# A fused message-passing kernel: the strip sums split into three bf16 parts on POOL and summed by node in three bf16 matmuls

## The chip, the cores and the metric

One core of one Trainium2 chip runs the whole program. The metric is the device time of one execution in microseconds (us). The engines are named as in the profile: PE (TensorE; PEld its weight loads), DVE (VectorE), ACT (ScalarE), POOL (GpSimd) and SP (SyncE, which here only issues DMAs).

## What is computed

A graph layer with 6,250 nodes and 106,250 edges, the edges sorted by the node that they lead to:

```python
h = _leaky(edge_attr @ Wm1.T + bm1)          # 5 -> 128, per edge
h = _leaky(h @ Wm2.T + bm2)                  # 128 -> 128, per edge
msg = h @ Wm3.T + bm3
aggr = jax.ops.segment_sum(msg, dst, num_segments=x.shape[0])
cat = jnp.concatenate([x, aggr], axis=-1)
nrm = (cat - mu) * jax.lax.rsqrt(var + 1e-05) * ln_g + ln_b
u = _leaky(nrm @ Wu1.T + bu1)                # 256 -> 214, per node
u = _leaky(u @ Wu2.T + bu2)                  # 214 -> 172
x = _layernorm(x + (u @ Wu3.T + bu3))        # 172 -> 128
```

Everything is float32.

## The kernel before

**Two stages.** In the edge stage every edge goes through the first two layers, and the second layer's outputs are summed by node into `accT` (feature by node, in SBUF). Wm3 is linear, so it is applied later, to the sums. In the node stage (12 groups of 4 tiles of 128 nodes, and a first one of one tile) the normalisation and the three upper layers run. The change lies in the edge stage.

**Turns and pieces.** The edge stage takes 1,024 edges in a *turn*; 8 turns are a *piece* of 8,192 edges, and there are 13 pieces, 104 turns. Input attributes are float32; POOL takes each piece apart into three bf16 parts (`split_piece`, L530 to L540: round to bf16, subtract, round, subtract; 128x384 elements a step), SP stores the parts to DRAM (`store_parts`) and loads them back as matmul operands, two turns to a chunk (`load_chunk`). An SP loop, `feed`, sets the order of these DMAs for a piece.

**One step.** The engines run a software pipeline, and at step s the PE does in this order: `layer2` of turn s-2 (8 float32 matmuls at L862, 8 bf16 ones at L867), `layer1` of turn s (L853), `strip_sums` of turn s-3 (L882) and `node_sums` of turn s-4 (L893, L895). Each float32 matmul has two records in the trace. The engines' programs are written out by hand, and each engine takes its instructions in the order in which they stand.

**The sums by node.** A turn's 1,024 sorted edges are cut into 4 strips of 256, and a strip's edges go to at most 32 neighbouring nodes. `strip_sums` multiplies the one-hot of each edge's place in its strip with `h2`, so that `ps[:, 4, 0:129]` holds 4x32 rows of sums, with a count in the last column. ACT copies them to `d_sb` (`take_strips`, L424), and signals `d_ready`. DVE makes `oh2` (L672), which says for each of the 128 rows which of the turn's 96 nodes it is, and two more one-hots, `ohp` and `cq`, for the counts (L673, L675). `node_sums` then multiplies `d_sb` with `oh2` in one float32 matmul (L893), and DVE adds the result to `accT` at a column read from a register (`add_turn`, L687). Around this:

- `take_strips` of turn i waits for `l2_done` of turn i-1, the end of the node sums before it.
- `strip_sums` waits for `acc_done` of the turn two before, that is for L687 of the step before.
- DVE's order in a step is L664 (the strips' one-hot), L653 twice (`h2`), L672, L673, L675, L687. DVE's queue waits for `d_ready` ahead of L675 and then loads the column for L687.

The program has a second branch (`general`) for data whose strips are wider, which does not run here. The line numbers below and in the rows are those of this kernel.

Of the kernel before, what the change touches and what calls it, by code (L numbers as in the profile page):

```python
# [14 lines left out]
P = 128  # L15
# [33 lines left out]
def gnn_kernel(nc, ea, dst_t, dst_g, x, wm1, wm1t, bm1, wm2t, bm2, wm3t, bm3, ln_g, ln_b,  # L49
               wu1t, bu1, wu2t, bu2, wu3t, bu3, out):  # L50
    ctx = ExitStack()
    with ctx:
# [68 lines left out]
        h2 = sb("h2", [P, 2, TT, WH])  # L121
        onehot = sb("onehot", [P, 2, TT, SW])
        d_sb = sb("d_sb", [P, 2, WH])
        oh2 = sb("oh2", [P, 2, TW])
        ohp = sb("ohp", [P, 2, P], BF16)
        cq = sb("cq", [P, 2, NT], BF16)
        accT = sb("accT", [P, NB * WIN])
# [60 lines left out]
        onehot_ready = sem("onehot_ready")  # L188
        s3_done = sem("s3_done")
        d_ready = sem("d_ready")  # L190
        pick_ready = sem("pick_ready")
        l2_done = sem("l2_done")
        cnt_done = sem("cnt_done")
# [74 lines left out]
        def _(sp):  # L268
# [62 lines left out]
            with sp.If(general < 1):  # L331
                def feed(q, store, load):
                    sp.wait_ge(parts_out, 48 * (q + 1))
                    load_chunk(q, 0, True)
                    load_chunk(q, 1, True)
                    if store:
                        store_parts(q + 1)
                    if load:
                        load_piece(q + 2)
                    load_chunk(q, 2, True)  # L340
                    load_chunk(q, 3, True)

                store_parts(1)
                load_piece(2)
                load_late()
                feed(1, True, True)
                load_x(0)
                with sp.Fori(2, PIECES - 2) as q:
                    feed(q, True, True)
                feed(PIECES - 2, True, False)  # L350
                load_x(1)
                feed(PIECES - 1, False, False)
                load_x(2)
# [166 lines left out]
        @block.gpsimd  # L520
        def _(pool):
            pool.memset(b2row[:, :], 0.0).then_inc(b2row_zero, 1)
            pool.iota(iota[:, :], pattern=[[1, WIN]], base=0, channel_multiplier=0,
                      allow_small_or_imprecise_dtypes=True).then_inc(consts, 1)
            pool.iota(pidx[:, :], pattern=[[0, 1]], base=0, channel_multiplier=1,
                      allow_small_or_imprecise_dtypes=True).then_inc(consts, 1)
            pool.memset(zero_pc[:, :], 0.0).then_inc(split_step, 1)

            def split_piece(q, first):
                pool.wait_ge(split_step, 3 * q + 1)  # L530
                pool.wait_ge(ea_in, 16 * (q + 1))
                if not first:
                    pool.wait_ge(parts_out, 48 * q)
                pool.tensor_tensor(ea_part[:, 0, :], ea_sb[:, :], zero_pc[:, :], ALU.add).then_inc(split_step, 1)  # L534
                pool.wait_ge(split_step, 3 * q + 2)
                pool.tensor_tensor(ea_sb[:, :], ea_sb[:, :], ea_part[:, 0, :], ALU.subtract).then_inc(split_step, 1)
                pool.wait_ge(split_step, 3 * q + 3)
                pool.tensor_tensor(ea_part[:, 1, :], ea_sb[:, :], zero_pc[:, :], ALU.add).then_inc(split_step, 1)
                pool.wait_ge(split_step, 3 * q + 4)
                pool.tensor_tensor(ea_part[:, 2, :], ea_sb[:, :], ea_part[:, 1, :], ALU.subtract).then_inc(parts_ready, 1)  # L540

            split_piece(0, True)
            pool.memset(h2[:, :, :, D:W], 1.0).then_inc(ones_ready, 1)
            pool.memset(half[:, :], -0.5).then_inc(consts, 1)
            pool.memset(eps[:, :], EPS).then_inc(consts, 1)
            pool.memset(ident[:, :], 0.0).then_inc(pool_ident, 1)
            pool.wait_ge(pool_ident, 1)
            pool.affine_select(out=ident[:, :], in_=ident[:, :], compare_op=ALU.not_equal, fill=1.0,
                               base=0, pattern=[[-1, P]], channel_multiplier=1).then_inc(pool_ident, 1)
            pool.wait_ge(wsplit, 6)  # L550
            for n in range(NB):
                pool.memset(accT[:, n * WIN:(n + 1) * WIN], 0.0).then_inc(acc_zero, 1)
            pool.memset(x_sb[:, NT - 1, :], 0.0).then_inc(x_zero, 1)

            with pool.Fori(1, PIECES) as q:
                split_piece(q, False)

            pool.wait_ge(late_in, 16 * N_LATE)
            pool.wait_ge(consts, 4)

            def add_bu3(s, par):
                nt, t0 = tiles_of(s), from_tile(s)
                if s >= 2:
                    pool.wait_ge(y_ready, s - 1)
                pool.tensor_tensor(xb[:, par, 0:nt, :], x_sb[:, t0:t0 + nt, :],
                                   bu3b[:, :].unsqueeze(1).to_broadcast([P, nt, D]), ALU.add).then_inc(xb_ready, 1)

            def scales(n, ready, step, used, used_per, mv_, r, m, done):
                nt, b = tiles_of(n), n % 2
                pool.wait_ge(ready, n + 1)  # L570
                if n >= 2:
                    pool.wait_ge(used, (n - 1) * used_per)
                pool.tensor_tensor(r[:, b, 0:nt], mv_[:, 0:nt, 1], eps[:, 0:nt], ALU.add).then_inc(step, 1)
                pool.tensor_scalar(m[:, b, 0:nt], mv_[:, 0:nt, 0], -1.0, None, ALU.mult).then_inc(step, 1)
                pool.wait_ge(step, 3 * n + 2)
                pool.tensor_tensor(r[:, b, 0:nt], r[:, b, 0:nt], half[:, 0:nt], ALU.pow).then_inc(step, 1)  # L576
                pool.wait_ge(step, 3 * n + 3)
                pool.tensor_tensor(m[:, b, 0:nt], m[:, b, 0:nt], r[:, b, 0:nt], ALU.mult).then_inc(done, 1)

            def pool_step(s, par, has):  # L580
                if has(-1):
                    scales(s - 1, ystats_ready, yrstd_step, out_ready, 1, ymv, yrstd, ymrs, yrstd_ready)
                if has(2):
                    scales(s + 2, stats_ready, rstd_step, nrm_ready, 2, mv, rstd, mrs, rstd_ready)
                if has(0):
                    add_bu3(s, par)

            node_steps(pool_step, -2, SUPERS)
# [247 lines left out]
        def _(pe):  # L836
# [5 lines left out]
            with pe.If(general < 1):  # L842
# [42 lines left out]
                                last.then_inc(s3_done, 1)  # L885

                def node_sums(i, j, has):
                    pe.wait_ge(d_ready, i + 1)
                    pe.wait_ge(pick_ready, i + 1)
                    if not has(3):  # L890

                        pe.wait_ge(acc_done, i)
                    pe.matmul(ps[:, 4, BY_NODE:BY_NODE + TW], d_sb[:, j % 2, 0:D], oh2[:, j % 2, :], start=True, stop=True)\  # L893
                        .then_inc(l2_done, 1)
                    pe.matmul(ps[:, 7, 0:NT], ohp[:, j % 2, :], cq[:, j % 2, :], start=not has(5), stop=True,  # L895
                              skip_group_check=True).then_inc(cnt_done, 1)

# [132 lines left out]
```

## Time and profile before

| | |
|---|---|
| time, median of 3 runs | 548.3 us (548.25 to 549.57) |
| the profiled execution | 548.35 us, of which the span of its trace is 546.3 us |
| mean granted clock of TensorE | 0.984 of full speed |
| busy: PE, DVE, ACT, POOL | 91%, 71%, 63%, 23% of the span |
| edge stage | some 20 to 390 us of the span |
| bytes over DMA | 34.1 MB |

The page of a profile gives these shares, a strip of the span in 40 slices, and the chain of work that ended last. A timeline row gives the start, the duration, the engine, the line and operation, output and inputs with their sizes, and how many records the row merges; in brackets stands how long the engine sat idle before it, and what released it.

### The profile page before, as it was taken

Reading aid. Unit: us, or ns where it says so; the run is one execution under the profiler, and the core shown is the slowest. Engines: PE = TensorE matmul, PEld = TensorE weight load, DVE = VectorE, ACT = ScalarE, POOL = GpSimd, SP = SyncE. Lnnn points to the kernel's source line nnn. Section 1 sums busy time; section 2 is a strip of 40 time slices with the busy share of each in tenths; the row PEclk is TensorE's granted clock in tenths of the full one; section 3 lists DMA queues with packets and bytes.
Section 4 is the critical chain, followed back from the end, with each engine's and each line's share of the span. In section 5 each row is a group of like instructions: output and inputs, shape, how many; then the busy total and the mean of one; then the engine's idle time right before and its main releaser. Section 6 shows DMA issues by size and latency. Waiting matters only on the chain.

```text
span 546.3 us, 15688 instructions
## 1 busy us (share of the span) xinstructions
PE 497.5 (91%) x5282; PEld 376.0 (69%) x5282; DVE 389.6 (71%) x1123; ACT 342.8 (63%) x636; POOL 125.0 (23%) x196
## 2 busy tenths in 40 slices
PE   0499999999999999999999999999589999999983
PEld 0387888887878787878787888888465555556541
DVE  4577787877777777787778777777666666766653
ACT  0276666666666666666666666666266877788752
POOL 5622020202020202020202000000034544455441
PEclk9999999999999999999999999999789999999997
DMA  3726322212131313130313133130000100010001
GB/s 100 224 53 181 114 76 68 76 51 93 36 100 33 104 32 111 32 112 32 112 32 112 32 97 109 32 97 0 2 1 14 32 20 21 19 39 21 19 20 38
DMA packets 41081, 34.10 MB, mean 62 GB/s; under 512 B 3647, under 2 KB 39291, under 8 KB 41059
## 3 DMA queue, kind: packets, MB, share of 16 engines
q1 hardware_dynamic: 40203, 33.56, 20.3%
q10 hardware_dynamic: 856, 0.27, 0.2%
q8 instruction: 11, 0.18, 0.1%
q14 instruction: 11, 0.09, 0.1%
HBM read 19.11 MB, written 14.71 MB: 62 GB/s over the span
## 4 chain that ended last, share of the span: by engine, by line
PE 70%; DVE 10%; ACT 6%; issue 5%; POOL 4%; DMA 3%; DVEq 1%; SPq 0%; POOLq 0%
PE ps L862 33%; PE ps L882 11%; PE ps L893 7%; PE ps L867 6%; PE ps L973 4%; PE ps L853 4%; PE ps L961 3%; POOL yrstd L576 3%; ACT o_sb L492 2%; DVE u L650 2%; ACT nrm L470 2%; DVE ybn L786 2%; ACT z L463 1%; DVE bn L743 1%; DVE y L780 1%
## 5 line engine op out<-in xcount | busy, mean ns | idle before, releaser
L862 PE MATMUL ps<-w2t,h 128*128 128x128 f32 x1664 | 213.2, 282 | 0.0
L862 PEld LDWEIGHTS ps<-w2t,h 128*128 128x128 f32 x1664 | 195.6, 193 | 1.2 <-issue 0.9
L653 DVE SCALAR_TENSOR_TENSOR h<-ps,relu 128x512 f32<-128x512 f32 x208 | 133.9, 685 | 72.7 <-ACT relu L414 72.7
L414 ACT ACTIVATE relu<-ps 128x512 f32<-128x512 f32 x208 | 112.9, 595 | 103.4 <-PE ps L867 103.4
L410 ACT ACTIVATE h<-ps 128x1024 f32<-128x1024 f32 x104 | 106.0, 1020 | 3.9 <-PE ps L853 3.9
L882 PE MATMUL ps<-h,onehot 128*32 128x129 f32 x1664 | 67.6, 279 | 7.3 <-DVE accT L687 7.3
L534 POOL TENSOR_TENSOR ea_part<-ea_sb,zero_pc 128x384 bf16<-128x384 f32 x13 | 13.0, 1002 | 234.3 <-DMA ea_sb<-in_ea 234.3
L882 PEld LDWEIGHTS ps<-h,onehot 128*32 128x32 f32 x1664 | 39.9, 109 | 34.7 <-issue 34.5
L853 PE MATMUL ps<-a,w 54*128 54x512 bf16 x208 | 39.9, 380 | 14.0 <-DMA a<-parts_dram 12.9
L650 DVE SCALAR_TENSOR_TENSOR u<-z 107x512 f32<-107x512 f32 (+3 forms) x52 | 35.3, 697 | 24.3 <-ACT z L463 22.9
L893 PE MATMUL ps<-oh,d_sb 128*128 128x96 f32 x208 | 48.3, 314 | 1.6 <-DVE accT L687 1.6
L961 PE MATMUL ps<-u,wu 107*86 107x512 f32 (+1 forms) x104 | 44.8, 574 | 2.9 <-DVE u L650 2.9
L664 DVE TENSOR_TENSOR onehot<-iota,dst_rel 128x256 f32<-128x256 f32 x104 | 44.8, 431 | 2.8 <-issue 2.1
L893 PEld LDWEIGHTS ps<-oh,d_sb 128*128 128x128 f32 x208 | 31.1, 189 | 22.3 <-issue 22.3
L961 PE MATMUL ps<-nrmT,wu 128*107 128x512 f32 (+1 forms) x104 | 45.2, 580 | 0.3 <-ACT nrmT L454 0.3
L424 ACT ACTIVATE d_sb<-ps 128x129 f32<-128x129 f32 x104 | 29.0, 278 | 25.6 <-issue 15.1
L867 PE MATMUL ps<-w,a 54*128 54x128 bf16 x832 | 41.5, 219 | 0.0
L675 DVE TENSOR_SCALAR cq<-iota,node_q,d_sb 128x49 bf16<-128x49 f32 x104 | 37.8, 364 | 1.3 <-ACT d_sb L424 1.2
L687 DVE TENSOR_TENSOR accT<-ps,accT 128x96 f32 x104 | 26.6, 256 | 15.1 <-issue 10.2
L672 DVE TENSOR_SCALAR oh<-iota,rel 128x96 f32<-128x96 f32 x104 | 33.4, 321 | 0.0
L867 PEld LDWEIGHTS ps<-w,a 54*128 54x128 bf16 x832 | 23.6, 94 | 12.6 <-issue 0.2
L961 PEld LDWEIGHTS ps<-u,wu 107*86 107x86 f32 x104 | 14.6, 154 | 25.5 <-issue 22.8
(80 smaller groups left out, 499.6 us busy)
## 6 DMA issues: line engine op xcount, KB each, us to landing
parts_dram<-ea_part SPq DMA_DIRECT2D x39, 288.0 KB, 3.0
a<-parts_dram SPq DMA_DIRECT2D x104, 108.0 KB
out<-o_sb SPq DMA_DIRECT2D x11, 256.0 KB, 2.3
ea_sb<-in_ea SPq DMA_DIRECT2D x13, 192.0 KB, 3.4
gdst<-in_dst_g SPq DMA_DIRECT2D x1, 416.0 KB
dst_sb<-in_dst_t SPq DMA_DIRECT2D x1, 416.0 KB, 5.3
wu<-in_wu1t SPq DMA_DIRECT2D x1, 214.0 KB
base_b<-base_dram SPq DMA_DIRECT2D x1, 208.0 KB, 3.3
```

The costliest lines, as they stand in the source:

```text
L410: act.activation(h1[:, j % 2, :, :], ps[:, 0:2, :], ACT.Relu, scale=1.0 - SLOPE).then_inc(h1_ready, 1)
L414: act.activation(relu2[:, j % 2, g, :], ps[:, z2_bank(j, g), :], ACT.Relu, scale=1.0 - SLOPE)\
L650: return dve.scalar_tensor_tensor(out=out_, in0=in_, scalar=SLOPE, in1=in_, op0=ALU.mult, op1=ALU.max)
L653: return dve.scalar_tensor_tensor(out=out_, in0=z, scalar=SLOPE, in1=relu, op0=ALU.mult, op1=ALU.add)
L664: dve.tensor_tensor(onehot[:, j % 2, :, :], iota[:, 0:SW].unsqueeze(1).to_broadcast([P, TT, SW]), dst_rel[:, bass.ds(i * TT, TT)].unsqueez ...
L675: dve.tensor_scalar(cq[:, j % 2, :], iota[:, 0:NT], node_q[:, bass.ds(i, 1)], d_sb[:, j % 2, D:W], ALU.is_equal, ALU.mult).then_inc(pick_r ...
L853: pe.matmul(ps[:, g, :], w54[part(g), 0, :], a54[part(g), j // 2, e0:e0 + GE], start=True, stop=True).then_inc(s1_done, 1)
L862: pe.matmul(ps[:, z2_bank(j, g), t * P:(t + 1) * P], h1[:, j % 2, g, t * P:(t + 1) * P], w2t[:, :], start=t == 0, stop=False, skip_group_c ...
L867: last = pe.matmul(ps[:, z2_bank(j, g), t * P:(t + 1) * P], a54[part(g), j // 2, e0:e0 + P], w54[part(g), 1, :], start=False, stop=True, s ...
L882: last = pe.matmul(ps[c * SW:(c + 1) * SW, 4, 0:W], onehot[:, j % 2, t, :], h2[:, j % 2, t, 0:W], start=n == 0, stop=n == TT // STRIPS - 1)
L893: pe.matmul(ps[:, 4, BY_NODE:BY_NODE + TW], d_sb[:, j % 2, 0:D], oh2[:, j % 2, :], start=True, stop=True)\
L961: last = pe.matmul(ps[0:rows, bank + m, 0:n], w[:, k, m * rows:(m + 1) * rows], act_in[:, k, 0:n], start=k == 0, stop=k == 1)
```

## The change

The sums of a turn's strips are taken apart on POOL as the attributes are: `d_part[0]` is `d_sb` rounded to bf16, `d_rest` what is left, `d_part[1]` that rounded, `d_part[2]` the rest. Four instructions of 128x128 elements a turn, each behind a semaphore of the one before, the first behind `d_ready`. `node_sums` waits for the fourth (`d_split`) and issues three bf16 matmuls into one accumulation, with `oh2` now bf16. POOL runs a turn loop of its own. The four steps that split a piece of attributes (128x384) no longer run back to back: each is put ahead of the strips' split in one of the last four turns of a piece. In `feed`, SP loads all four chunks first, and only then stores the next piece's parts and loads the attributes of the one after.

```diff
-        oh2 = sb("oh2", [P, 2, TW])
+        oh2 = sb("oh2", [P, 2, TW], BF16)
+        d_rest = sb("d_rest", [P, 2, D])
+        d_part = sb("d_part", [P, 2, 3, D], BF16)
@@ SP
                 def feed(q, store, load):
                     sp.wait_ge(parts_out, 48 * (q + 1))
-                    load_chunk(q, 0, True)
-                    load_chunk(q, 1, True)
+                    for k in range(CHUNKS):
+                        load_chunk(q, k, True)
                     if store:
                         store_parts(q + 1)
                     if load:
                         load_piece(q + 2)
-                    load_chunk(q, 2, True)
-                    load_chunk(q, 3, True)
@@ POOL
-            with pool.Fori(1, PIECES) as q:
-                split_piece(q, False)
+            split_piece(1, False)
+
+            pool.wait_ge(flag_ready, 1)
+            general = pool.value_load(flag[0:1, 0:1], min_val=0, max_val=1)
+            with pool.If(general < 1):
+                def split_strips(i, j):
+                    pool.wait_ge(d_ready, i + 1)
+                    pool.tensor_tensor(d_part[:, j % 2, 0, :], d_sb[:, j % 2, 0:D], zero_pc[:, 0:D], ALU.add).then_inc(d_step, 1)
+                    pool.wait_ge(d_step, 3 * i + 1)
+                    pool.tensor_tensor(d_rest[:, j % 2, :], d_sb[:, j % 2, 0:D], d_part[:, j % 2, 0, :], ALU.subtract)\
+                        .then_inc(d_step, 1)
+                    pool.wait_ge(d_step, 3 * i + 2)
+                    pool.tensor_tensor(d_part[:, j % 2, 1, :], d_rest[:, j % 2, :], zero_pc[:, 0:D], ALU.add).then_inc(d_step, 1)
+                    pool.wait_ge(d_step, 3 * i + 3)
+                    pool.tensor_tensor(d_part[:, j % 2, 2, :], d_rest[:, j % 2, :], d_part[:, j % 2, 1, :], ALU.subtract)\
+                        .then_inc(d_split, 1)
+
+                def piece_turns(q, split):
+                    for j in range(BODY):
+                        if split and j >= 4:
+                            split_quarter(q + 2, j - 4, False)
+                        split_strips(q * BODY + j, j)
+
+                piece_turns(0, True)
+                with pool.Fori(1, PIECES - 2) as q:
+                    piece_turns(q, True)
+                for q in range(PIECES - 2, PIECES):
+                    piece_turns(q, False)
@@ PE
                 def node_sums(i, j, has):
-                    pe.wait_ge(d_ready, i + 1)
+                    pe.wait_ge(d_split, i + 1)
                     pe.wait_ge(pick_ready, i + 1)
@@
-                    pe.matmul(ps[:, 4, BY_NODE:BY_NODE + TW], d_sb[:, j % 2, 0:D], oh2[:, j % 2, :], start=True, stop=True)\
-                        .then_inc(l2_done, 1)
+                    for p in range(3):
+                        last = pe.matmul(ps[:, 4, BY_NODE:BY_NODE + TW], d_part[:, j % 2, p, :], oh2[:, j % 2, :],
+                                         start=p == 0, stop=p == 2)
+                    last.then_inc(l2_done, 1)
```

How the instructions stand on POOL in the loop over pieces, before (L is the line; L534 to L540 are the four steps of `split_piece`, and nothing else is in the loop):

```order
L534 TENSOR_TENSOR ea_part<-ea_sb,zero_pc 128x384
L535 REGISTER_ALU
L536 TENSOR_TENSOR ea_sb<-ea_sb,ea_part 128x384
L537 REGISTER_ALU
L538 TENSOR_TENSOR ea_part<-ea_sb,zero_pc 128x384
L539 REGISTER_ALU
L540 TENSOR_TENSOR ea_part<-ea_sb,ea_part 128x384
```

And in the changed kernel, from the end of a piece's fourth turn to the end of its fifth (L537 is now the first step of a piece's split, L569 to L576 are `split_strips`):

```order
L576 TENSOR_TENSOR d_part<-d_rest,d_part 128x128
L532 ISA
L534 ISA
L536 REGISTER_ALU
L537 TENSOR_TENSOR ea_part<-ea_sb,zero_pc 128x384
L568 REGISTER_ALU
L569 TENSOR_TENSOR d_part<-d_sb,zero_pc 128x128
L570 ISA
L571 TENSOR_TENSOR d_rest<-d_sb,d_part 128x128
L573 REGISTER_ALU
L574 TENSOR_TENSOR d_part<-d_rest,zero_pc 128x128
L575 REGISTER_ALU
```

So in four turns of a piece one 128x384 step stands on POOL directly ahead of the four 128x128 steps.

On SP, in the changed loop of `feed`, from the last chunk's loads on (L324 loads a chunk, L281 stores parts, L286 loads attributes; before, the three stores and the load stood between the second and the third chunk):

```order
L324 DMA a<-parts_dram 54x2x512
L324 ISA
L324 DMA a<-parts_dram 54x2x512
L278 REGISTER_ALU
L281 ISA
L281 DMA parts_dram<-ea_part 128x3x384
L281 ISA
L281 DMA parts_dram<-ea_part 128x3x384
L281 ISA
L281 DMA parts_dram<-ea_part 128x3x384
L286 ISA
L286 DMA ea_sb<-in_ea 128x384
```

The stores of the next piece's parts have moved behind the fourth chunk, which waits for the PE to have read the old one.

## Rows read from the trace of the kernel before

**Rows 1.** The page, busy time by engine, share of the span and instructions
```profile
PE 497.5 (91%) x5282; PEld 376.0 (69%) x5282; DVE 389.6 (71%) x1123; ACT 342.8 (63%) x636; POOL 125.0 (23%) x196
```

**Rows 2.** The page, chain of work that ended last, shares by engine and line
```profile
PE ps L862 33%; PE ps L882 11%; PE ps L893 7%; PE ps L867 6%; PE ps L973 4%; PE ps L853 4%; PE ps L961 3%; POOL yrstd L576 3%; ACT o_sb L492 2%; DVE u L650 2%; ACT nrm L470 2%; DVE ybn L786 2%; ACT z L463 1%; DVE bn L743 1%; DVE y L780 1%
```

**Rows 3.** Timeline, one turn with POOL idle: start us, us, engine, instructions
```profile
253.60 0.30 PEld L893 LDWEIGHTS ps<-oh,d_sb 128*128 128x128 f32 x2 [0.20 <-issue]
...
253.79 0.13 PEld L895 LDWEIGHTS ps<-cq,ohp 128*128 128x128 bf16 x1
...
253.90 1.86 PEld L862 LDWEIGHTS ps<-w2t,h 128*128 128x128 f32 x16
...
254.15 0.28 ACT L424 ACTIVATE d_sb<-ps 128x129 f32<-128x129 f32 x1 [0.15 <-issue]
...
254.74 0.26 DVE L672 TENSOR_SCALAR oh<-iota,rel 128x96 f32<-128x96 f32 x1
...
255.50 0.26 DVE L687 TENSOR_TENSOR accT<-ps,accT 128x96 f32 x1
255.75 0.42 DVE L664 TENSOR_TENSOR onehot<-iota,dst_rel 128x256 f32<-128x256 f32 x1
255.89 0.23 PEld L867 LDWEIGHTS ps<-w,a 54*128 54x128 bf16 x8
...
256.07 0.10 PEld L853 LDWEIGHTS ps<-a,w 54*128 54x128 bf16 x2
...
256.43 0.38 PEld L882 LDWEIGHTS ps<-h,onehot 128*32 128x32 f32 x16 [0.26 <-issue]
...
256.95 0.69 DVE L653 SCALAR_TENSOR_TENSOR h<-ps,relu 128x512 f32<-128x512 f32 x1 [0.77 <-ACT relu L414]
```

**Rows 4.** Timeline of PE, the node sums of two turns, 22 turns apart
```profile
302.77 0.46 PE L893 MATMUL ps<-oh,d_sb 128*128 128x96 f32 x2
...
377.90 0.46 PE L893 MATMUL ps<-oh,d_sb 128*128 128x96 f32 x2
```

**Rows 5.** Timeline of POOL, first step of two successive pieces' splits
```profile
154.38 1.00 POOL L534 TENSOR_TENSOR ea_part<-ea_sb,zero_pc 128x384 bf16<-128x384 f32 x1 [23.88 <-DMA ea_sb<-in_ea]
...
182.35 1.01 POOL L534 TENSOR_TENSOR ea_part<-ea_sb,zero_pc 128x384 bf16<-128x384 f32 x1 [23.87 <-DMA ea_sb<-in_ea]
```

**Rows 6.** Timeline, a turn in which POOL splits a piece
```profile
268.31 1.00 POOL L538 TENSOR_TENSOR ea_part<-ea_sb,zero_pc 128x384 bf16<-128x384 f32 x1
268.40 0.98 DVE L672 TENSOR_SCALAR oh<-iota,rel 128x96 f32<-128x96 f32 x1
...
269.39 0.95 POOL L540 TENSOR_TENSOR ea_part<-ea_sb,ea_part 128x384 bf16<-128x384 f32 x1
...
270.31 0.24 DVE L687 TENSOR_TENSOR accT<-ps,accT 128x96 f32 x1
...
270.67 0.41 PEld L882 LDWEIGHTS ps<-h,onehot 128*32 128x32 f32 x16 [0.83 <-issue]
```

**Rows 7.** Waits: who waited for whom, us in total, times, longest us
```profile
PE ps L882 <- DVE accT L687: 7.3, 10, 1.9
```

**Rows 8.** Groups of POOL instructions by shape: busy us, mean ns
```profile
L534 POOL TENSOR_TENSOR ea_part<-ea_sb,zero_pc 128x384 bf16<-128x384 f32 x13 | 13.0, 1002 | 234.3 <-DMA ea_sb<-in_ea 234.3
...
L536 POOL TENSOR_TENSOR ea_sb<-ea_sb,ea_part 128x384 f32<-128x384 f32 x13 | 12.0, 924 | 1.0
...
L565 POOL TENSOR_TENSOR xb<-x_sb,bu3b 128x128 f32<-128x128 f32 x1 | 0.5, 458 | 0.0
```

**Rows 9.** Timeline, a POOL instruction behind a semaphore of POOL's own
```profile
10.46 0.38 POOL L548 TENSOR_SCALAR_AFFINE_SELECT ident<-ident 128x128 f32<-128x128 f32 x1 [0.17 <-POOL ident L546]
```

**Rows 10.** Timeline, the last turn of the edge stage
```profile
387.76 0.28 ACT L424 ACTIVATE d_sb<-ps 128x129 f32<-128x129 f32 x1 [2.64 <-PE ps L895]
...
389.30 0.50 PEld L893 LDWEIGHTS ps<-oh,d_sb 128*128 128x128 f32 x2 [1.76 <-issue]
```

**Rows 11.** DMA issues: KB each, median us to landing
```profile
parts_dram<-ea_part SPq DMA_DIRECT2D x39, 288.0 KB, 3.0
```

More of the change, by code:

```diff
@@ L190, in gnn_kernel @@
         d_ready = sem("d_ready")
+        d_step = sem("d_step")
+        d_split = sem("d_split")
         pick_ready = sem("pick_ready")
@@ L527, in _, with split_quarter @@
             pool.memset(zero_pc[:, :], 0.0).then_inc(split_step, 1)
-            def split_piece(q, first):
[L530 to L540, printed above, removed]
+            def split_quarter(q, n, first):
+                pool.wait_ge(split_step, 3 * q + n + 1)
+                if n == 0:
+                    pool.wait_ge(ea_in, 16 * (q + 1))
+                    if not first:
+                        pool.wait_ge(parts_out, 48 * q)
+                    pool.tensor_tensor(ea_part[:, 0, :], ea_sb[:, :], zero_pc[:, :], ALU.add).then_inc(split_step, 1)
+                elif n == 1:
+                    pool.tensor_tensor(ea_sb[:, :], ea_sb[:, :], ea_part[:, 0, :], ALU.subtract).then_inc(split_step, 1)
+                elif n == 2:
+                    pool.tensor_tensor(ea_part[:, 1, :], ea_sb[:, :], zero_pc[:, :], ALU.add).then_inc(split_step, 1)
+                else:
+                    pool.tensor_tensor(ea_part[:, 2, :], ea_sb[:, :], ea_part[:, 1, :], ALU.subtract).then_inc(parts_ready, 1)
+            def split_piece(q, first):
+                for n in range(4):
+                    split_quarter(q, n, first)
             split_piece(0, True)
@@ L553, in _ @@
             pool.memset(x_sb[:, NT - 1, :], 0.0).then_inc(x_zero, 1)
-            with pool.Fori(1, PIECES) as q:
-                split_piece(q, False)
+            split_piece(1, False)
[23 more added lines that the diff above has]
+                    piece_turns(q, False)
+            with pool.Else():
+                with pool.Fori(2, PIECES) as q:
+                    split_piece(q, False)
             pool.wait_ge(late_in, 16 * N_LATE)
```

## Prediction

> **What bounds the kernel now.** I read the busy shares first: the PE is busy for 91% of the span, POOL for 23% [rows 1]. The chain that ended last lies mostly on PE lines, and the matmul that the change replaces has 7% of it [rows 2]; so what leaves the PE in the edge stage should shorten the run. Then one turn in time [rows 3]. PE's weight loads follow each other without a long hole, from the node sums at 253.60 to the strip sums at 256.43. Over 22 turns in which POOL does nothing a turn is (377.90 - 302.77) / 22 = 3.415 us [rows 4]: the PE sets it.
>
> The trace also shows a loss that belongs to POOL. Between two pieces' splits lie 182.35 - 154.38 = 27.97 us [rows 5], where 8 quiet turns would be 27.32: 0.65 us more. The turn with a split says why [rows 6]. L672 is issued on DVE at 268.40, 0.09 behind POOL's L538, and ends 0.07 behind POOL's end, after 0.98 us where the quiet turn has 0.26 [rows 3]. DVE's L687 is then late, and the strip sums wait for it: ten times, 7.3 us in all, one of them 1.9 at the end of the stage [rows 7]. By the Trainium skill's page "SBUF — State Buffer", section "Who interferes with whom", DVE instructions in a two-port mode or with two SBUF inputs share a port pair with POOL, and the second to issue is blocked until the first has ended. The trace agrees for L672.
>
> **The matmul.** Removed: one float32 matmul of 128x96. From its first weight load to the load of L895 there are 0.19 us, and 0.11 more to the next turn's first [rows 3]. Added: three bf16 matmuls in its place. No row has bf16 weights on all 128 rows back to back. The nearest are L867's: eight loads of 54x128, in pairs on two halves of the array, between 255.89 and 256.07, thus 0.045 us a pair, each half with one load and 128 columns in that time [rows 3]. Three at 0.045 are 0.14. The other end is the spacing of the float32 loads, 0.19 / 2 = 0.095, which makes 0.29. I take 0.14: the type and the number of columns are L867's, and 96 columns are fewer than its 128. **Saved on the PE: 0.05 us a turn, 3.365 instead of 3.415;** over 104 turns -5.2 us. The ends are -0.10 (if L895's 0.11 shrinks too) and +0.10.
>
> **What is now between two engines.** The three matmuls wait for four POOL instructions that wait for `d_sb`. The copy L424 starts 0.55 behind the node sums' load (254.15 - 253.60), for it waits until they are done, and takes 0.28 [rows 3]. Then POOL must hear of it (0.17, as L548 behind a semaphore [rows 9]), do its four, and the PE must hear of that (L687's end to L882's load is 270.67 - 270.55 = 0.12 [rows 6]). So there is a loop from node sums to node sums: **turn = 0.55 + 0.28 + 0.17 + 0.12 + C = 1.12 + C**, C being POOL's four. If this is above 3.365, POOL sets the turn.
>
> C: POOL's instruction of that size takes 0.458 us [rows 8]; the 384-element ones take 1.00 with a bf16 output and 0.92 without, whose third would be 0.31 to 0.33 and leave out the fixed part. I take 0.45 each, so 1.80. Between dependent ones 0.08 (268.31 + 1.00 to 269.39 [rows 6]), three times, 0.24. DVE takes the shared port in between: L672 and L673 cost POOL some 0.04 each, as L540 took 0.95 in [rows 6]. L664 is issued at 255.75, when POOL's third will be running, gets in behind it, and the fourth then waits, between nothing and L664's whole 0.42 less the gap of 0.08; I take 0.14. C = 1.80 + 0.24 + 0.08 + 0.14 = 2.26, with ends of 1.6 and 2.7. **The loop asks for 3.38 us: a hair above the PE.**
>
> **DVE's side.** L673 slips in behind POOL's first, L675 waits for POOL's second, until 254.43 + 0.17 + 2 x 0.45 + 0.08 = 255.6. But L687 starts at 255.50 in any case, 1.07 behind `d_sb` (254.43), since its register is loaded behind that wait; at most it slips to 255.65, ends at 255.9, and the strip sums at 256.43 want it 0.12 ahead [rows 3]. So I cost this at nothing; what hides it is 0.4 us of room, and each us beyond would come back in full on the PE. L664, at 255.75 + 0.42 until now, ends by 256.5, and L653 comes at 256.95 after 0.77 us of idle time [rows 3]: no loss.
>
> **The piece's split.** Each step (1.00 us and 0.08) now stands ahead of a chain, in 4 of 8 turns. POOL then needs 2.26 + 0.08 + 1.08 = 3.42 a turn, 0.04 more than the loop: 44 turns (pieces 2 to 12) at 3.42, 60 at 3.38. In exchange no split step meets L672 or L675, because it starts when the chain is over, at about 256.9, and ends when the next `d_sb` comes. The nine stalls of a split go: 9 x 0.65 = **-5.9 us**.
>
> **SP.** The stores of a piece's parts move behind two more chunks, by about four turns; the parts are wanted by the loads of the piece after, two turns later, 6.8 us against 3.0 to landing [rows 11], and those chunks by the PE four turns later still. Nothing. One of the loads of x lies behind such a store; it delays a chunk by a few us within that cover. Nothing either.
>
> **The end of the stage.** In the last turn nothing covers POOL. `d_sb` is ready at 388.04, the node sums' load is at 389.30 [rows 10]; now it comes at 388.04 + 0.17 + 2.1 + 0.12 = 390.4, +1.1, and the turn before loses some 0.2: **+1.3 us**.
>
> **The sum.** 60 x (3.38 - 3.415) = -2.1; 44 x (3.42 - 3.415) = +0.2; splits -5.9; end +1.3; together -6.5. Against the profiled execution's 548.35 (2.05 more than its span, and at the median of 548.3) that is 541.8, say **542 us**. Less than 0.3%, 1.6 us, could not be told from no change.
>
> **The rivals.**
> 1. *POOL's chain sets a longer turn.* For it: the forecast's loop has no room at all, and rests on a wait of L664 taken at a third of its bound. If POOL's fourth waits for the whole of L664 (0.34 rather than 0.14) the loop is 3.58 and the split turns are 3.62: 60 x 0.165 + 44 x 0.205 = +18.9, -5.9, +1.4: **562.8**. It decides from C = 2.32 on: turns of 3.44 and 3.48 cost 60 x 0.025 + 44 x 0.065 = 4.4 us, which is all that the splits' 5.9 leaves over the end's 1.3. Against it: L664 has most of its 256 elements to itself while POOL's instruction is only being issued. Chance 0.24.
> 2. *The bf16 weight loads do not come at 0.045.* At the float32 loads' spacing of 0.095 the PE's turn is 3.51: 104 x 0.095 = +9.9, -5.9, +1.3: **553.7**. For it: L867's loads go to two halves of the array, and these three to all of it. Against it: each half alone keeps the 0.045. The Trainium skill's page "TensorE: Matmul & The Clock Gate", section "Back-to-back issue gap", speaks against the change here: it gives about 81 ns for each weight load and matmul of 128 columns in a stream. An estimate by that page: 0.24 us for the three, 0.05 more than before, and the run would end near 549. L867's rows are faster than that. Chance 0.12.
> 3. *The loop stays under the PE and L895's load moves up too.* POOL's instructions at 0.43, and L664 ahead of POOL's third or cheap: C = 2.1, the PE sets the turn at 3.33: 104 x -0.085 = -8.8, -5.9, +1.2: **534.9**. Chance 0.20.
> 4. *What is hidden stays hidden and nothing else.* The collisions of DVE and POOL move into every turn and give back the 5.9, the turn staying at 3.41: **549.1**. Chance 0.08.
>
> **How the numbers follow.** The forecast has 0.36, from 538 to 546. Faster: the forecast, rival 3, and the near end of rival 1, 0.60. Same: rival 4 and some of rival 2, 0.12. Slower: rivals 1 and 2 for the rest, 0.28. The range reaches from a bit under rival 3 to where rival 2 ends and rival 1 begins, **534 to 559**; left out are the far half of rival 1 and a gain above 14 us. The sign of the change hangs on 0.05 us of POOL a turn. The likeliest case alone has 538 to 546.
>
> **What would show it.** Right: node sums' loads 3.36 to 3.40 apart in turns without a split step; three bf16 matmuls spaced by about 0.05; POOL's four at 0.45 each, its last ending 0.1 ahead of the node sums; L672 or L675 lengthened by 0.1 to 0.4 in every turn, without the PE waiting for L687; POOL busy for some 300 us. The loop shows as a wait of PE for POOL at the node sums. Wrong: a turn above 3.45 with PE waiting for POOL (rival 1); a turn above 3.45 without such a wait (rival 2); strip sums that wait for L687 in every turn (rival 4); a chunk's matmul that waits for a DMA, which I cost at nothing.

## The result and the profile after

The changed kernel takes 528.85 us (median of 4 runs, 527.9 to 529.16), the kernel before 548.92 in the same comparison: ratio 0.964, 95% interval 0.9621 to 0.9659. It is faster by 20 us where 6 were forecast, and below the range.

The page of the changed kernel, busy time by engine, to be read against [rows 1]:

```profile
PE 482.1 (92%) x5386; PEld 359.9 (68%) x5386; DVE 432.4 (82%) x1123; ACT 342.3 (65%) x636; POOL 312.4 (59%) x612
```

POOL works 187 us more, DVE 43 us more without an instruction more, and the PE 15 us less. The timeline of one turn, as [rows 3] (L930 is the three bf16 matmuls, L933 the count, L898 the next turn's first matmul, L426 ACT's copy, L569 to L576 POOL's four, L708, L709 and L711 DVE's one-hots, L723 the addition, L700 the strips' one-hot):

```profile
255.71 0.15 PEld L930 LDWEIGHTS ps<-oh,d_part 128*128 128x128 bf16 x3 [0.20 <-issue]
...
255.81 0.10 PEld L933 LDWEIGHTS ps<-cq,ohp 128*128 128x128 bf16 x1
...
255.85 1.87 PEld L898 LDWEIGHTS ps<-w2t,h 128*128 128x128 f32 x16
...
256.10 0.28 ACT L426 ACTIVATE d_sb<-ps 128x129 f32<-128x129 f32 x1
...
256.45 0.41 POOL L569 TENSOR_TENSOR d_part<-d_sb,zero_pc 128x128 bf16<-128x128 f32 x1 [0.37 <-ACT d_sb L426]
256.86 0.26 DVE L708 TENSOR_SCALAR oh<-iota,rel 128x96 bf16<-128x96 f32 x1
256.94 0.44 POOL L571 TENSOR_TENSOR d_rest<-d_sb,d_part 128x128 f32<-128x128 f32 x1
257.03 0.43 DVE L709 TENSOR_SCALAR ohp<-iota,node_p 128x128 bf16<-128x128 f32 x1
257.39 0.57 DVE L711 TENSOR_SCALAR cq<-iota,node_q,d_sb 128x49 bf16<-128x49 f32 x1
257.46 0.45 POOL L574 TENSOR_TENSOR d_part<-d_rest,zero_pc 128x128 bf16<-128x128 f32 x1
...
257.88 0.24 DVE L723 TENSOR_TENSOR accT<-ps,accT 128x96 f32 x1
257.99 0.43 POOL L576 TENSOR_TENSOR d_part<-d_rest,d_part 128x128 bf16<-128x128 f32 x1
258.38 1.18 POOL L541 TENSOR_TENSOR ea_part<-ea_sb,zero_pc 128x384 bf16<-128x384 f32 x1
...
258.96 0.15 PEld L930 LDWEIGHTS ps<-oh,d_part 128*128 128x128 bf16 x3 [0.20 <-issue]
```

From the node sums' first load to the next turn's L898 there are now 0.14 us where there were 0.30. The turn is 258.96 - 255.71 = 3.25 us. POOL's last part is ready at 258.42, 0.54 ahead of the PE. And the waits of the whole edge stage away from its end (60 to 360 us) name POOL nowhere as someone whom the PE waited for:

```profile
ACT relu L416 <- PE ps L903: 91.2, 92, 1.3
POOL d_part L569 <- ACT d_sb L426: 72.6, 73, 1.4
PEld ps L918 <- issue: 24.3, 92, 0.3
PEld ps L930 <- issue: 18.2, 91, 0.2
DVE h L689 <- ACT relu L416: 16.7, 80, 0.5
PEld ps L898 <- issue: 0.3, 1, 0.3
```

POOL waits for `d_sb`, and the strip sums no longer wait for DVE's addition [rows 7]. One turn in eight is longer, at the edge between two rounds of the PE's loop (experiment 8). In the timeline of PE's loads L898 starts late there, with nobody to wait for (the first such turn):

```profile
68.77 0.10 PEld L933 LDWEIGHTS ps<-cq,ohp 128*128 128x128 bf16 x1
...
69.12 1.86 PEld L898 LDWEIGHTS ps<-w2t,h 128*128 128x128 f32 x16 [0.26 <-issue]
```

The last turn, as [rows 10], with POOL's chain in the open, 2.41 us of it idle on the PE:

```profile
367.04 0.28 ACT L426 ACTIVATE d_sb<-ps 128x129 f32<-128x129 f32 x1 [2.93 <-PE ps L933]
...
368.90 0.43 POOL L576 TENSOR_TENSOR d_part<-d_rest,d_part 128x128 bf16<-128x128 f32 x1
369.38 0.21 PEld L930 LDWEIGHTS ps<-oh,d_part 128*128 128x128 bf16 x3 [2.54 <-POOL d_part L576]
```

**Where the time went.** I read the start of every turn's node sums in both traces. From the first to the last they take 355.75 us before (33.55 to 389.30) and 336.50 after (32.88 to 369.38), 19.25 less. That divides into four terms:

| | before | after | difference |
|---|---|---|---|
| 99 ordinary turns | 3.414 each | 3.254 each | -15.8 |
| what longer turns have above that | 6.4: nine turns with a stall from POOL's splits, 6.2, and one at the PE's loop edge, 0.2 | 2.1, eleven turns at the PE's loop edge | -4.3 |
| the last four turns | 11.4 | 12.3 | +0.9 |
| sum | | | -19.2 |

The rest of the difference is a start 0.7 us earlier; the node stage is the same to 0.3 us. From 28 us to the last turn of the edge stage the granted clock of TensorE is full (1.00) in both traces, so the ordinary and the longer turns owe nothing to the clock.

### The profile page after: what moved, and what is told of

Same layout as the page of the kernel before. It is cut to its first block, busy times and chain, and to the rows that moved or that the text cites. A ratio compares the mean times of both kernels' runs of the same rounds, so it can differ in the third digit from the quotient of the medians.

```text
span 526.1 us, 16623 instructions
## 1 busy us (share of the span) xinstructions
PE 482.1 (92%) x5386; PEld 359.9 (68%) x5386; DVE 432.4 (82%) x1123; ACT 342.3 (65%) x636; POOL 312.4 (59%) x612
## 4 chain that ended last, share of the span: by engine, by line
PE 73%; DVE 9%; ACT 6%; POOL 5%; issue 3%; DMA 3%; SPq 0%; DVEq 0%; POOLq 0%
PE ps L898 38%; PE ps L918 11%; PE ps L903 7%; PE ps L1011 5%; PE ps L930 5%; PE ps L889 4%; PE ps L999 3%; POOL yrstd L612 3%; ACT o_sb L494 2%; DVE u L686 2%; ACT nrm L472 2%; DVE ybn L822 2%; ACT z L465 2%; DVE bn L779 1%; DVE y L816 1%
## 5 line engine op out<-in xcount | busy, mean ns | idle before, releaser
L898 PE MATMUL ps<-w2t,h 128*128 128x128 f32 x1664 | 212.9, 282 | 0.2
L898 PEld LDWEIGHTS ps<-w2t,h 128*128 128x128 f32 x1664 | 195.4, 193 | 2.5 <-issue 1.2
L569 POOL TENSOR_TENSOR d_part<-d_sb,zero_pc 128x128 bf16<-128x128 f32 x104 | 45.1, 434 | 92.0 <-ACT d_sb L426 88.9
L918 PE MATMUL ps<-h,onehot 128*32 128x129 f32 x1664 | 67.5, 279 | 2.4 <-DVE accT L723 2.3
L700 DVE TENSOR_TENSOR onehot<-iota,dst_rel 128x256 f32<-128x256 f32 x104 | 66.2, 637 | 1.1 <-issue 1.0
L711 DVE TENSOR_SCALAR cq<-iota,node_q,d_sb 128x49 bf16<-128x49 f32 x104 | 59.1, 568 | 0.9 <-ACT d_sb L426 0.9
L918 PEld LDWEIGHTS ps<-h,onehot 128*32 128x32 f32 x1664 | 39.6, 109 | 29.5 <-issue 29.5
L574 POOL TENSOR_TENSOR d_part<-d_rest,zero_pc 128x128 bf16<-128x128 f32 x104 | 47.3, 455 | 8.1
L571 POOL TENSOR_TENSOR d_rest<-d_sb,d_part 128x128 f32<-128x128 f32 x104 | 44.6, 429 | 8.2
L576 POOL TENSOR_TENSOR d_part<-d_rest,d_part 128x128 bf16<-128x128 f32 x104 | 44.6, 429 | 8.2
L709 DVE TENSOR_SCALAR ohp<-iota,node_p 128x128 bf16<-128x128 f32 x104 | 46.8, 450 | 0.0
L930 PE MATMUL ps<-oh,d_part 128*128 128x96 bf16 x312 | 31.4, 210 | 2.4 <-POOL d_part L576 2.4
L609 POOL TENSOR_TENSOR yrstd<-ymv,eps 128x4 f32<-128x4 f32 (+1 forms) x13 | 2.6, 198 | 49.8 <-DVE ymv L827 49.8
```

Source lines behind the costliest of these rows:

```text
L574: pool.tensor_tensor(d_part[:, j % 2, 1, :], d_rest[:, j % 2, :], zero_pc[:, 0:D], ALU.add).then_inc(d_step, 1)
L700: dve.tensor_tensor(onehot[:, j % 2, :, :], iota[:, 0:SW].unsqueeze(1).to_broadcast([P, TT, SW]), dst_rel[:, bass.ds(i * TT, TT)].unsqueez ...
L711: dve.tensor_scalar(cq[:, j % 2, :], iota[:, 0:NT], node_q[:, bass.ds(i, 1)], d_sb[:, j % 2, D:W], ALU.is_equal, ALU.mult).then_inc(pick_r ...
L898: pe.matmul(ps[:, z2_bank(j, g), t * P:(t + 1) * P], h1[:, j % 2, g, t * P:(t + 1) * P], w2t[:, :], start=t == 0, stop=False, skip_group_c ...
L918: last = pe.matmul(ps[c * SW:(c + 1) * SW, 4, 0:W], onehot[:, j % 2, t, :], h2[:, j % 2, t, 0:W], start=n == 0, stop=n == TT // STRIPS - 1)
L930: last = pe.matmul(ps[:, 4, BY_NODE:BY_NODE + TW], d_part[:, j % 2, p, :], oh2[:, j % 2, :], start=p == 0, stop=p == 2)
```

## The experiments

Each has 4 runs of its own (the second 7), against the kernel before on the same chip. Turns are the distances between node sums' first loads.

**1. The float32 matmul back, POOL's split kept.**

```diff
-                    for p in range(3):
-                        last = pe.matmul(ps[:, 4, BY_NODE:BY_NODE + TW], d_part[:, j % 2, p, :], oh2[:, j % 2, :],
-                                         start=p == 0, stop=p == 2)
-                    last.then_inc(l2_done, 1)
+                    pe.matmul(ps[:, 4, BY_NODE:BY_NODE + TW], d_sb[:, j % 2, 0:D], oh2[:, j % 2, :], start=True, stop=True)\
+                        .then_inc(l2_done, 1)
```

> The changed kernel with its one float32 matmul back; POOL still splits the strips' sums (the parts are not read) and the PE still waits for the last part. Theory A (the gain is the PE's time, 0.16 us a turn, as the node sums' loads show): the turn goes back to 3.41, the time to about 528.9 + 104 x 0.16 = 545.5, less what a stall at the PE's loop edge gives back (2), so 543 to 546. Theory B (the gain comes mostly from the split steps' new places and SP's order): it stays below 535.

543.97 us, ratio 0.9919 (0.9902 to 0.9936). The turn is 3.413 again. So of the 20 us, 15 are the PE's own, and 4.5 have come from the rest of the change although POOL has 187 us more to do.

**2. Only the splits spread.** POOL's four instructions a turn are left away, it just follows `d_ready`; the node sums are one float32 matmul that waits for `d_ready`.

```diff
                 def split_strips(i, j):
                     pool.wait_ge(d_ready, i + 1)
-                    pool.tensor_tensor(d_part[:, j % 2, 0, :], d_sb[:, j % 2, 0:D], zero_pc[:, 0:D], ALU.add).then_inc(d_step, 1)
...
-                    pe.wait_ge(d_split, i + 1)
+                    pe.wait_ge(d_ready, i + 1)
```

> The kernel before with only the attributes' split steps spread over four turns and SP's new order; POOL does nothing with the strips' sums, the node sums are one float32 matmul. Theory A: the collisions of a piece's split with DVE go, 9 to 10 x 0.65 = 6 us, so 542 to 543. If the spread steps still hit L672 or L675 it stays at 546 to 549. Against the run with the split kept it also prices POOL's strip split with the float32 matmul: A expects 1 us (the end of the stage).

546.15 us, ratio 0.996 (0.9948 to 0.9972): 2 us slower than with POOL's extra work in it, and most of the 6 us are not there. The theory as I had put it failed. The timeline of POOL and DVE in a turn that is 3.50 long shows why (here L699, L700 and L702 are DVE's one-hots):

```profile
99.78 0.28 ACT L426 ACTIVATE d_sb<-ps 128x129 f32<-128x129 f32 x1 [0.27 <-issue]
...
100.22 0.92 POOL L539 TENSOR_TENSOR ea_sb<-ea_sb,ea_part 128x384 f32<-128x384 f32 x1 [2.36 <-ACT d_sb L426]
100.25 0.94 DVE L699 TENSOR_SCALAR oh<-iota,rel 128x96 f32<-128x96 f32 x1
```

A POOL that has nothing else to do starts the split step right behind `d_sb`, and that is just where DVE's one-hots begin: L699 takes 0.94 us instead of 0.26. In the changed kernel the strips' four instructions stand in that place, and the split step comes behind them.

**3. No strip split, but the bf16 matmuls.** As 2, with the three matmuls on parts that are set to zero once, so the sums by node are left out.

> The changed kernel without POOL's four instructions a turn; the three bf16 matmuls read parts that are zero, so the sums by node are left out. The node sums wait for ACT's copy alone. Theory A (POOL's chain and its port conflicts with DVE are hidden in the changed kernel): 527 to 528.5, that is only the end of the stage (about 1 us) less. Rival C (the conflicts lengthen turns even though the PE shows no wait for them): 522 to 525.

530.71 us, ratio 0.968 (0.9664 to 0.9697): 2 us slower than the changed kernel. Its ordinary turns are 3.25, as the changed kernel's; three turns a piece are longer, mostly 3.38 to 3.49, as in 2, where three are 3.49 to 3.61; one of the three is the turn at the PE's loop edge, which is 3.43 in the changed kernel too. So POOL's four instructions a turn, and the 43 us more that DVE's take beside them, cost nothing, and both guesses that I had written down missed the sign.

**4. One bf16 matmul instead of three** (the two lower parts are left out of the sums).

```diff
-                    for p in range(3):
+                    for p in range(1):
```

> The changed kernel with one bf16 matmul instead of three, so the two lower parts are left out of the sums. Theory A (each bf16 matmul costs its spacing, 0.033 us, in full on the PE): 528.9 - 104 x 0.067 = 521.9. Rival C (something else sets the turn by now: DVE, which is busy 92% of it, or POOL's chain with the split steps): 525 to 528.9.

522.19 us, ratio 0.9516 (0.9495 to 0.9537). The turn is 3.170, 0.083 less for two matmuls, 0.0415 each. With the clock granted in full that is close to what 96 columns at 2.4 GHz would be (0.040), and more than the 0.033 between the loads. The PE sets the turn down to here.

**5. POOL's last instruction of a turn twice,** so five in the chain.

```diff
                     pool.tensor_tensor(d_part[:, j % 2, 2, :], d_rest[:, j % 2, :], d_part[:, j % 2, 1, :], ALU.subtract)\
+                        .then_inc(d_more, 1)
+                    pool.wait_ge(d_more, i + 1)
+                    pool.tensor_tensor(d_part[:, j % 2, 2, :], d_rest[:, j % 2, :], d_part[:, j % 2, 1, :], ALU.subtract)\
                         .then_inc(d_split, 1)
```

> The changed kernel with POOL's last instruction of a turn done twice in a row (same result), so five instead of four. The changed kernel's rows give POOL's four 1.97 us, the rest of the loop from node sums to node sums 0.39 + 0.28 + 0.07 + 0.10, thus 2.81 against a turn of 3.25, and 3.2 for a turn with a split step. Theory A (POOL's chain is hidden, but with little room): one more, 0.51 us, makes 3.33 and, with a split step, 3.7: 60 x 0.08 + 44 x 0.45 = +25, so 550 to 556. Rival (the room is larger than the loop says): 529 to 535.

550.76 us, ratio 1.0048 (1.003 to 1.0066). One instruction more on an engine that is busy for 59% turns 20 us of gain into a small loss. The PE now waits for POOL in 74 turns (waits between 80 and 340 us), and one turn's timeline shows the loop:

```profile
PEld ps L934 <- POOL d_part L580: 23.8, 74, 0.5
```

```profile
95.95 0.43 POOL L580 TENSOR_TENSOR d_part<-d_rest,d_part 128x128 bf16<-128x128 f32 x1
...
96.43 0.16 PEld L934 LDWEIGHTS ps<-oh,d_part 128*128 128x128 bf16 x3 [0.36 <-POOL d_part L580]
...
96.82 0.28 ACT L427 ACTIVATE d_sb<-ps 128x129 f32<-128x129 f32 x1 [0.16 <-issue]
...
97.18 0.42 POOL L570 TENSOR_TENSOR d_part<-d_sb,zero_pc 128x128 bf16<-128x128 f32 x1 [0.80 <-ACT d_sb L427]
```

0.39 to the copy, 0.28 for it, 0.08 to POOL, and 0.05 from POOL's end to the PE. With POOL's five at 2.56 from 97.18 (the last ends at 99.74) that is 3.36, and the next node sums' load is at 99.79, 3.36 later. The loop of the prediction is real; the changed kernel is below it. The room differs by turn: in the changed kernel a turn without a split step has 0.5 us of it, but in one with a split step POOL is taken from 256.45 to 259.56 in the timeline above, 3.11 us, and 0.08 to the next instruction make 3.2 of the 3.25.

**6. A piece's split in one burst,** all four steps ahead of the fifth turn's strips.

```diff
-                        if split and j >= 4:
-                            split_quarter(q + 2, j - 4, False)
+                        if split and j == 4:
+                            split_piece(q + 2, False)
```

> The changed kernel with all four steps of a piece's split ahead of the fifth turn's strips, instead of one in each of four turns. Theory A: that turn's parts come 4.3 us late less the 1.25 that POOL idles and some 0.4 of room, so 2.7 us a piece, 11 pieces: 558. Rival (a burst only costs DVE its port as before the change, 0.65 a piece): 536.

569.67 us, ratio 1.0397 (1.0379 to 1.0414). In each of the eleven pieces one turn is 5.93 to 5.95, 2.7 above the ordinary, as reckoned. In nine of them the turn behind it is 4.84 to 4.91, 1.6 above the ordinary, which I had not foreseen; in the other two it is 3.30. The PE's loads in one turn of each kind:

```profile
78.90 0.16 PEld L930 LDWEIGHTS ps<-oh,d_part 128*128 128x128 bf16 x3 [2.49 <-POOL d_part L576]
...
79.09 2.63 PEld L898 LDWEIGHTS ps<-w2t,h 128*128 128x128 f32 x16
...
109.22 0.16 PEld L930 LDWEIGHTS ps<-oh,d_part 128*128 128x128 bf16 x3 [2.50 <-POOL d_part L576]
...
109.41 1.86 PEld L898 LDWEIGHTS ps<-w2t,h 128*128 128x128 f32 x16
```

And the same two turns as stretches (length, busy time of PE, PEld, DVE, ACT and POOL, granted clock, DMA share, GB/s):

```profile
78.90:83.74 4.84, 4.84 (x46) 3.86 (x47) 1.61 (x4) 2.28 (x4) 1.80 (x4) 0.65 0.01 4
109.22:112.52 3.30, 3.30 (x47) 2.72 (x47) 1.15 (x4) 1.89 (x4) 1.79 (x4) 1.00 0.00 0
```

The PE is busy through both and waits in neither; the longer one runs for most of its time at half the clock, 1.2 GHz (0.65 on average), the other at the full 2.4 GHz. So it is for all eleven: behind the PE's 2.5 us of idle time the granted clock fell in nine turns, at 0.65 on average each, and stayed at 1.00 in the two of 3.30. The stalls make 11 x 2.7 = 29.6 us, which is what the theory had; the nine slow turns add 14.5.

**7. SP's old order,** stores and attribute load between the second and third chunk.

```diff
-                    for k in range(CHUNKS):
+                    for k in range(2):
                         load_chunk(q, k, True)
...
+                    for k in range(2, 4):
+                        load_chunk(q, k, True)
```

> The changed kernel with SP's old order in the feed: stores and attribute load between the second and third chunk. Theory A: no change, 528.3 to 529.4, since no engine waits for a DMA in the edge stage. Rival: with the parts now ready later, SP holds the third chunk back and the PE waits for it, 532 or more.

559.83 us, ratio 1.0215 (1.0175 to 1.0256). The rival is right. Waits on SP and on the PE, 80 to 340 us:

```profile
SPq L281 <- POOL ea_part L545: 150.9, 9, 16.9
```

```profile
PEld ps L891 <- DMA a<-parts_dram: 19.3, 9, 3.0
```

The spread split ends later in a piece, SP stands up to 16.9 us before the stores, and the two chunks behind them come too late. Not all of the 31 us are these waits: behind six of the eleven stalls the granted clock fell as in experiment 6, to 0.65 to 0.71 on average over a turn of 4.44 to 4.89, and these six are 9 us of it. The DMAs of the changed kernel do cost nothing, but only because SP's order was changed along with POOL's.

**8. The PE's loop unrolled twice,** 16 turns a round.

```diff
-                edge_steps(pe, pe_edge_step)
+                for j in range(BODY):
+                    pe_edge_step(j, j, lambda n, j=j: j >= n)
+                with pe.Fori(0, (PIECES - 1) // 2) as m:
+                    for j in range(2 * BODY):
+                        pe_edge_step(m * (2 * BODY) + (BODY + j), j % BODY, lambda n: True)
+                for j in range(LAG):
+                    pe_edge_step(TURNS + j, j, lambda n, j=j: n > j)
```

> The changed kernel with the PE's loop over pieces unrolled twice (16 turns a round, 6 rounds instead of 12). The changed kernel has one turn of 3.43 or 3.44 among seven of 3.25 in each round. Theory A (the PE's own loop edge costs it): every second one goes, 5 or 6 x 0.18 = 1 us, 527.9, and the profile shows them 16 turns apart. Rival (the cause lies on another engine, as POOL's split step or DVE): they stay 8 turns apart and the time stays.

527.37 us (526.04 to 528.43), ratio 0.9631 (0.9604 to 0.9657). There are six long turns (3.44 to 3.61) where the changed kernel has eleven, and from the second on they are 16 turns apart and not 8, so they belong to the edge of the PE's own loop. By its time alone, 1.5 us, this version can't be told surely from the changed kernel.

**9. The float32 matmul with half of its columns,** on top of experiment 1: 48 of 96 columns multiplied and added, so half of the node sums are left out.

```diff
-                    pe.matmul(ps[:, 4, BY_NODE:BY_NODE + TW], d_sb[:, j % 2, 0:D], oh2[:, j % 2, :], start=True, stop=True)\
+                    pe.matmul(ps[:, 4, BY_NODE:BY_NODE + TW // 2], d_sb[:, j % 2, 0:D], oh2[:, j % 2, 0:TW // 2], start=True, stop=True)\
```

> The run with the float32 matmul and the split kept (543.97 us, 3.413 a turn), but only 48 of the 96 columns are multiplied and added, so half of the node sums are left out. The float32 matmul takes 0.285 us of a turn (3.413 against 3.17 with one bf16 matmul of 0.0415), while its first load and the next one are 0.19 apart. If it is paced by its columns (4 x 96 at 2.4 GHz are 0.16), half of them save 0.08 a turn: 536. If it is paced by its weight loads, the turn stays near 3.41: 542 to 544.

541.13 us, ratio 0.9877 (0.9861 to 0.9894). The turn is 3.373, 0.040 less, between the two. If columns cost the same all the way, 96 of them carry 0.08 of the float32 matmul's 0.285, and 0.2 does not depend on them.

**10. Each part multiplied twice,** six bf16 matmuls; the node sums are doubled.

> The changed kernel with each part multiplied twice, six bf16 matmuls, so the node sums are doubled. If each costs 0.0415 as from one to three, the turn is 3.25 + 0.125 = 3.38 and the time 528.9 + 13 - 1.5 (the long turn of each loop round is absorbed) = 540 to 541. Rival, by the loads' spacing of 0.033 that the rows show: 3.35, 538 or less.

541.63 us, ratio 0.9884 (0.986 to 0.9909). The turn is 3.382: 0.043 for each of the three more. With experiment 4 that gives a line: 3.13 and 0.042 a matmul. One float32 matmul, 3.413, is worth 6.8 bf16 ones here.

**11. The PE's loop unrolled four times,** 32 turns a round.

> The changed kernel with the PE's loop over pieces unrolled four times (32 turns a round, 3 rounds). If each round costs one long turn of +0.18 to 0.35 and nothing else, it saves some 0.6 us on the run with 16 turns (527.37), 526.5 to 527.2. If the longer code costs the PE something, it is no faster than that.

537.84 us, ratio 0.9807 (0.9785 to 0.9828): 10 us slower than with 16. All ordinary turns are 3.25, but the two edges between the three rounds now take 6.4 and 5.4 us more than an ordinary turn (timeline of PE's loads at the first, the last row cut short at 12 of 16 loads):

```profile
147.25 0.10 PEld L933 LDWEIGHTS ps<-cq,ohp 128*128 128x128 bf16 x1
151.16 2.64 PEld L898 LDWEIGHTS ps<-w2t,h 128*128 128x128 f32 x12 [3.81 <-issue]
```

At each edge 3.8 us are idle time. The rest, 2.6 and 1.6 us, is the clock, which fell to half in the idle time of the first edge and 0.8 us behind that of the second; the stretch at the first (columns as in experiment 6):

```profile
149.78:156.61 6.83, 5.44 (x42) 4.53 (x42) 0.86 (x2) 1.09 (x2) 1.16 (x2) 0.50 0.01 2
```

One more thing differs. From 100 to 330 us the DMA queues (packets, MB, share of 16 engines) of the changed kernel have no instruction packet, and those of the kernel with 16 turns have none either:

```profile
q1 hardware_dynamic: 20670, 18.33, 25.7%
```

With 32 turns they have 29, some 16 KB each:

```profile
q1 hardware_dynamic: 19727, 16.95, 24.0%
q8 instruction: 29, 0.48, 0.8%
```

So with 32 turns instructions are loaded all through this stretch, and with 8 or 16 none are. That the 3.8 us are a wait for such a load fits this, but is not shown: one packet falls into each idle stretch, and takes 0.9 us of it.

**12. The splits spread, each step behind DVE's strips' one-hot,** on top of experiment 2.

```diff
                         if split and j >= 4:
+                            pool.wait_ge(onehot_ready, q * BODY + j + 2)
                             split_quarter(q + 2, j - 4, False)
```

> The run with the split steps spread only (float32 matmul, no strip split on POOL, 546.15 us), with one thing more: each split step also waits on POOL until DVE has made the next strips' one-hot, the last instruction of its step that needs the shared port. In the run without that wait each step starts 0.15 us behind d_sb, lies on L672's successor and lengthens turns by about 0.12, 0.12 and 0.19 a piece. Theory (it is the place of the split step beside DVE's one-hots that costs, and the strips' chain happened to push it behind them): these go, 11 x 0.4 = 4.5 us, 541 to 543. Rival (the cost lies in the spreading itself, or in SP): it stays at 545 to 547.

542.83 us, ratio 0.9891 (0.9875 to 0.9908), 3.3 us less than without that wait (another chip, but its kernel before is within 0.3 us). One POOL row and the one-hots beside it:

```profile
101.88 0.92 POOL L539 TENSOR_TENSOR ea_sb<-ea_sb,ea_part 128x384 f32<-128x384 f32 x1 [2.64 <-DVE onehot L692]
```

```profile
103.28 0.26 DVE L700 TENSOR_SCALAR oh<-iota,rel 128x96 f32<-128x96 f32 x1
```

The turns are 3.41, and twelve are longer, by 0.02 to 0.09; all but the first of them are turns at the PE's loop edge. So what the spreading is worth hangs on where in the turn the step falls.

## Why the prediction was wrong

Its sign was right. Its size was not, 20 us instead of 6 and 5 us below the range, and neither was what sets the turn: it had POOL's loop a hair above the PE, with a wait of the PE for POOL at the node sums as its sign. The PE sets the turn (experiments 4 and 10), and such a wait is there in the last turn alone. Nearest was rival 3 (PE sets the turn, L895's load moves up too, 534.9), which had 0.20.

- **The PE's saving, "0.05 us a turn", is the step that failed.** It is 0.16, outside the ends of -0.10 and +0.10. The three bf16 matmuls were taken well: 0.14 forecast, 0.125 measured (experiments 4 and 10). Mis-sized was what they replace. I read 0.19 us off the distance from the matmul's first weight load to the next instruction's load, and left the 0.11 behind that to the count's matmul [rows 3]. By experiments 1, 4 and 10 the float32 matmul takes 3.413 - 3.128 = 0.285 of a turn, and behind bf16 matmuls the next load follows 0.04 after the count's. The distance between two loads, 0.19, was not what this matmul took of the turn. 0.11 more than forecast in 99 turns make 11 of the missing 13 us, but they could show only because the next step was wrong as well.
- **The loop through ACT and POOL, 1.12 + C = 3.38, failed with it.** At 3.38 it would have held the turn there whatever the PE saved, and the forecast would have been 542 with the right price of the matmul too. The loop exists (in experiment 5 its parts add up to the turn), but each part was taken too long: 0.55 to the copy is 0.39, since it contained the float32 matmul's end (0.55 again in experiment 1, 0.31 with the one bf16 matmul of experiment 4); 0.17 to POOL is 0.07; 0.12 to the PE is 0.05; and POOL's four are 1.97 (256.45 to 258.42), not 2.26. Together 2.76 against a turn of 3.25. Its turns of 3.38 and 3.42, in place of the PE's 3.365, had kept the other 3 us out of the forecast. The 0.45 for an instruction was right (0.41 to 0.46), the 0.08 between them too. L664 (now L700) is what pays in the encounter with POOL's fourth: it takes 0.64 instead of 0.43 on average, and POOL's fourth stays at 0.43. Behind L700 it is the split step that pays, 1.19 and 1.10 us instead of the 1.00 and 0.92 of experiment 2. Hence rival 1 (0.24) did not come; it begins one POOL instruction further on.
- **The splits' collisions, -5.9.** They were 6.2 in nine turns and are gone, right in size. But the reason, that a spread step starts when the chain is over, holds only because the chain is there (experiments 2, 3 and 12).
- **DVE "at nothing"** was right: its one-hots lengthen as the lock on the port makes them, and neither the strip sums nor anything else waits.
- **SP "nothing"** was right for the change as it is, and experiment 7 shows what it guards against.
- **The end, +1.3,** is +0.9.
- **Not foreseen:** 2.1 us at the edges of the PE's loop. In the kernel before that turn is 3.43 too, in the two rounds in which POOL splits nothing, and there it is only 0.02 above an ordinary one of 3.41: it did not shrink with the others. In experiments 1, 10 and 4, with ordinary turns of 3.41, 3.38 and 3.17, it is 3.47, 3.52 to 3.54 and 3.43. What sets it is open.
- Rival 2 (slower loads) and rival 4 (collisions in every turn) did not happen: the bf16 loads are 0.033 apart, and the waits list none of L918 for DVE's addition.

The Trainium skill's figure in "TensorE: Matmul & The Clock Gate", section "Back-to-back issue gap", 81 ns for a load and matmul of 128 columns in a stream, is not what these runs show: 42 ns for 96 columns with their load, which at the same rate would be 56 for 128. The lock described in the Trainium skill's "SBUF — State Buffer", section "Who interferes with whom", agrees with the traces where POOL's instruction was first: L699 takes 0.94 beside POOL's 0.92 in experiment 2. The other way round they agree less well. Above, POOL's L571 starts 0.08 behind DVE's L708, with 0.18 of it still to run, and takes 0.44 where the shortest POOL instructions of this size in the stage take 0.41: it was held up by some 0.03, not by 0.18.

## What to carry to other kernels

Price an instruction that is to be removed from a turn by the period with and without it, or by all that shifts behind it, not by the gap between its own rows: the float32 matmul of 96 columns cost 0.285 us where its loads were 0.19 apart, as much as seven bf16 ones. Work moved to an engine that idles is free as long as the loop it closes is shorter than the turn; add up that loop, and each engine's turn with its odd extra work, since the room here was 0.5 us in one turn and next to nothing in another, and one instruction more lost everything. When two engines share a port, what counts is where in the turn they meet: the same split steps cost 3.3 us or nothing by where they stood (experiments 2 and 12), and a step that moves on one queue can make another queue (SP's) the bound. And look at the granted clock behind a stall of the PE before its price is put down to waiting: in experiment 6 a third of the 41 us lost was the clock.

## What the runs showed that I had not expected

- More work on POOL made the kernel faster: 543.97 us with the strips' split beside 546.15 without, and 528.85 beside 530.71, since it held the piece's split off DVE's one-hots.
- A float32 matmul of 128x128 weights and 96 columns behind the strip sums takes 0.285 us of the PE's turn, a bf16 one 0.042.
- The edge of the PE's loop costs 0.18 to 0.36 us above a turn of 3.25 with 8 or 16 turns in a round. With 32 it costs 5.4 to 6.4 us, of which 3.8 are idle time and the rest is the halved clock, and instructions are loaded all through the stage. Whether the idle time is a wait for them is open.
- After 2.5 us of idle time the PE's clock fell to half in nine turns of eleven in experiment 6, and stayed full in two behind the same 2.5 us.
